# Five small reorderings in a split-precision attention kernel: a group mean, a whole tile, a bank, an unpack line and a bias product

### What does this kernel compute?

```python
def _L0_conv_ref(x, gn_w, gn_b, w_qkv, b_qkv, w_proj, b_proj):   # x: (8, 512, 1024) per call
    xn = _group_norm(xf, gn_w, gn_b)                              # 32 groups of 16 channels
    qkv = jnp.einsum('oc,bcl->bol', w_qkv, xn) + b_qkv[None, :, None]
    q, k, v = ...                                                 # 8 heads of 64
    weight = jnp.einsum('bct,bcs->bts', q * scale, k * scale)
    weight = jax.nn.softmax(weight, axis=1)                       # over t
    a = jnp.einsum('bts,bcs->bct', weight, v)
    return xf + jnp.einsum('oc,bcl->bol', w_proj, a) + b_proj
def _L1_attn_ref(x, W_qkv, b_qkv, W_out, b_out):                  # linear attention on tokens
    k = jax.nn.softmax(k, axis=-2)
    context = jnp.einsum('bhtd,bhtv->bhdv', k, v)
    out = jnp.einsum('bhtd,bhdv->bhtv', q, context)
    return out @ W_out.T + b_out
def _L1_ffn_ref(x, qidx, scales, W):
    w_lora = NF4_TABLE[qidx] * scales                             # 4-bit codes, blocks of 64
    return (x @ w_lora.T) @ W.T
x = _L0_conv_ref(x, ...); t = tokens of x
t = t + _L1_attn_ref(_ln_t(t), ...)
t = t + _L1_ffn_ref(_ln_t(t), ...)
```

### What does the change do?

The second group-mean product on TensorE goes ahead of the two chunk 1 products of the last prologue tile (K01). The whole part of input tile 0 is formed by DVE, between the statistics of chunk 3 and the deviations of the second half, and no longer by ACT. The first V tile goes to the bank of Q01 and the second to that of K01 (before: the other way round). In unit 8 the first of two unpack lines goes ahead of the subtraction of the maxima on GpSimd. The query bias product stands between the two pairs of context matrices.

```diff
--- before.py
+++ after.py
@@ -82,7 +82,7 @@
         _pair = max(_k, 0) // SC
         if _k == 2 * _duo - 1:
             _free = pv_banks(1 - _pair % 2)
-            if _k % SC == SC - 1:
+            if _k > 0 and _k % SC == SC - 1:
                 _turn = 1
             for _tile in _first + _second:
                 BANK_USERS.append((_tile, _free[_turn]))
@@ -170,7 +170,8 @@
 WARM_UP = (3, 2, 6)
 
 
-SCALED_BY_ACT = (0, 1, 2, 3, 7)
+SCALED_BY_ACT = (1, 2, 3, 7)
+SCALED_BY_DVE = (0, 4, 5, 6)
 GN_STEPS = 9
 
 
@@ -581,8 +582,9 @@
                 prologue([last], 0, n)
             for n in range(2):
                 prologue(three[:1], 1, n)
+            group_means(1)
+            for n in range(2):
                 prologue([last], 1, n)
-            group_means(1)
             for c in range(2):
                 prologue(three[1:], c, 0)
             group_spreads(1)
@@ -796,9 +798,9 @@
                     context(m)
             ffn_matrix(0)
             ffn_matrix(1)
-            for g in range(PAIRS // 2):
-                context_matrices(g)
+            context_matrices(0)
             query_bias()
+            context_matrices(1)
             ffn_matrix(2)
             ffn_matrix(3)
             for c in range(CH):
@@ -890,7 +892,7 @@
             for n in range(4):
                 xn_high(n)
             qk_weight_high(0, 0)
-            for n in range(4):
+            for n in range(1, 4):
                 xn_whole(n)
             act.wait_ge(gn_chain, 2 * GN_STEPS)
             for n in range(4, 8):
@@ -1169,7 +1171,7 @@
                 if n in SCALED_BY_ACT:
                     dve.wait_ge(x_scaled_act, SCALED_BY_ACT.index(n) + 1)
                 else:
-                    dve.wait_ge(x_scaled, n - 3)
+                    dve.wait_ge(x_scaled, SCALED_BY_DVE.index(n) + 1)
                 dve.wait_ge(xn_hi, n + 1)
                 nc.vector.tensor_tensor(xn[:, LO, c, cols(half)], xn_scaled[:, c, cols(half)], xn[:, HI, c, cols(half)].bitcast(F32),
                                         ALU.subtract).then_inc(xn_lo, 1)
@@ -1182,6 +1184,7 @@
             scale_and_shift(0)
             statistics(2)
             statistics(3)
+            xn_whole(0)
             deviations(1)
             split_qk_weight(0, 0)
             variances(1)
@@ -1589,13 +1592,15 @@
                             nf4_line_of(step)
                         if k in W_SUM:
                             w_sum(*W_SUM[k])
+                    elif k == SC:
+                        nf4_line_of(nf4_steps(k)[0])
                     shifts(k)
                 if k > 0:
                     scaled_values(k - 1)
                 if k % 2 == 1:
                     shifts(k)
                 if k < NF4_THIN_UNIT:
-                    for step in nf4_steps(k):
+                    for step in nf4_steps(k)[1 if k == SC else 0:]:
                         nf4_line_of(step)
                 if k in W_SUM and k % 2 == 1:
                     w_sum(*W_SUM[k])
```

### Where does the old version spend its time?

One profiled execution on the slowest core, in us unless ns is written; L12 is line 12 of the kernel. 1 busy time (PEld: TensorE's weight loads), 2 busy tenths in 40 slices (PEclk: granted clock), 3 DMA queues, 4 the chain that ended last, 5 costly groups with the idle time before them and its releaser, 6 DMA issues.

```text
span 355.4 us, 5340 instructions; the slowest of 8 cores (354.2 to 355.4 us)
## 1 busy us (share of the span) xinstructions
PE 338.9 (95%) x1820; PEld 231.3 (65%) x1820; DVE 263.8 (74%) x416; ACT 176.9 (50%) x423; POOL 171.2 (48%) x297
## 2 busy tenths in 40 slices
PE   0998999999999999999999999999999999999996
PEld 0875666575465555655344467788888778878775
DVE  2587666767788778678887499869994375489886
ACT  1677555543777668766766935603181332224200
POOL 0234244665677667686444414968650500048450
PEclk9999999999999999999999999999999999999999
DMA  7936000000006000000620023000012000000033
GB/s 188 326 137 240 1 2 0 1 2 0 0 2 238 2 0 3 1 0 2 236 61 1 2 95 143 0 0 2 0 29 91 2 3 0 0 0 2 0 118 120
DMA packets 5786, 18.19 MB, mean 51 GB/s; under 512 B 1024, under 2 KB 1536, under 8 KB 4864
## 3 DMA queue, kind: packets, MB, share of 16 engines
q1 hardware_dynamic: 5760, 17.86, 14.9%
HBM read 15.76 MB, written 2.10 MB: 50 GB/s over the span
## 4 chain that ended last, share of the span: by engine, by line
PE 72%; DVE 9%; POOL 7%; issue 6%; ACT 4%; DMA 2%; SPq 0%; POOLq 0%; DVEq 0%; ACTq 0%
PE fill L430 15%; PE scores L504 12%; PE pv_ps L430 12%; PE scores L430 11%; PE fill L517 8%; PE pv_ps L517 6%; POOL total L1633 5%; DVE neg_max L1075 2%; DMA x_in<-in_x 2%; ACT probs L912 2%; PE fill L484 2%; PE pv_ps L484 2%; DVE centred_t L1256 1%; PE pv_ps L685 1%; DVE scaled L1427 1%
## 5 line engine op out<-in xcount | busy, mean ns | idle before, releaser
L912 ACT ACTIVATE probs<-scores,neg_max 128x512 f32<-128x512 f32 x128 | 86.2, 686 | 53.0 <-DVE neg_max L1075 47.2
L1075 DVE TENSOR_REDUCE neg_max<-scores 128x2 f32<-128x1024 f32 x56 | 67.0, 1216 | 22.1 <-PE scores L504 22.0
L504 PE MATMUL scores<-qq,kk 64*128 64x512 f32 x384 | 53.7, 407 | 1.6 <-ACT probs L912 1.1
L504 PEld LDWEIGHTS scores<-qq,kk 64*128 64x128 f32 x384 | 33.8, 184 | 26.1 <-issue 13.4
L517 PE MATMUL pv_ps<-probs,vs 128*64 128x512 f32 x128 | 30.1, 601 | 0.8 <-POOL vs L1566 0.7
L1540 POOL TENSOR_TENSOR max_shift<-joint_max,neg_max 128x4 f32<-128x4 f32 x32 | 11.6, 361 | 38.1 <-DVE joint_max L1082 38.0
L517 PE MATMUL fill<-probs,vs 128*64 128x512 f32 x128 | 29.8, 600 | 0.1
L1633 POOL TENSOR_TENSOR total<-tok 128x512 f32<-128x512 f32 x4 | 6.9, 1715 | 41.4 <-DVE tok L1432 28.7
L430 PE MATMUL pv_ps<-xn,wqk 128*128 128x512 f32 x96 | 26.1, 397 | 0.5 <-ACT xn L876 0.5
L912 ACT ACTIVATION_READ_ACCUMULATOR probs<-scores,neg_max 128x1 f32 x128 | 25.9, 203 | 0.0
L1566 POOL TENSOR_TENSOR vs<-v_sb,factor 128x128 f32<-128x128 f32 x64 | 24.3, 400 | 2.5
(11 more groups left out here) (200 smaller groups left out, 672.7 us busy)
## 6 DMA issues: line engine op xcount, KB each, us to landing
x_in<-in_x SPq DMA_DIRECT2D x4, 512.0 KB, 7.2
raw_qk<-in_w_qk SPq DMA_DIRECT2D x8, 256.0 KB, 11.3
wkv_raw<-in_w_kv SPq DMA_DIRECT2D x1, 2048.0 KB, 9.2
x_res<-in_x SPq DMA_DIRECT2D x4, 512.0 KB, 6.8
out<-tok SPq DMA_DIRECT2D x7, 256.0 KB, 2.3
raw_v<-in_w_v SPq DMA_DIRECT2D x1, 1024.0 KB, 12.2
raw_p<-in_w_proj SPq DMA_DIRECT2D x1, 1024.0 KB, 8.2
nf_q<-in_qidx SPq DMA_DIRECT2D x1, 1024.0 KB, 10.1
```

What stands on the lines that cost most here:

```text
L504: mm = pe.matmul(s_ps[half][:, cols(h)], kk[rows, pair % 2, a, s * P:(s + 1) * P], qq[rows, pair % 2, m, cols(half)], start=(n == 0), stop ...
L912: nc.scalar.activation(probs[at][:, h, cols(half)], s_ps[half][:, cols(h)], ACT.Exp, bias=neg_max[:, at, half, h:h + 1], accum_out=row_sum ...
L1075: nc.vector.tensor_reduce(neg_max[:, k % DEEP, half, :], s_ps[half][:, :].rearrange("p (h n) -> p h n", h=2), AX_X, ALU.max, negate=True). ...
```

### How long did it take before?

| | before |
|---|---|
| time, median of 3 runs | 357.19 us (357.09 to 357.32) |
| profiled execution | 357.24 us, span 355.4 us |
| spans of the 8 cores | 354.2 to 355.4 us, granted clock 1.00 on each |
| PE busy | 338.9 us (95%) |
| DVE busy | 263.8 us (74%) |
| ACT busy | 176.9 us (50%) |
| POOL busy | 171.2 us (48%) |
| chain that ended last | PE 72%, DVE 9%, POOL 7%, issue 6%, ACT 4%, DMA 2% |
| unpack line on POOL (L1535) | 26 of the shape shown on the page, mean 662 ns |

### Faster or slower?

About level: a run takes 0.32% less time than it did.

| | before | after |
|---|---|---|
| median, runs on the same chip | 357.35 us | 356.19 us |
| ratio, 95% interval | | 0.9968 (0.9958 to 0.9978) |
| profiled execution, span of its slowest core | 357.24, 355.4 us (core 0) | 356.36, 354.5 us (core 4) |
| PE busy | 338.9 us (95%) | 339.8 us (96%) |

Single executions of kernels with and without the change ran at 383 to 403 us with the granted clock of one die's cores down to between 0.82 and 0.89 (401.81 us in one of the eight after), and the ratios leave them out. From the page of the kernel after: busy times, and the chain that ended last.

What follows compares the result with a forecast made beforehand. The prediction took PE to bound the kernel (busy 95% of the span, 72% of the chain of waits). Its terms, 0.5 + 0.6 + 0.4 = 1.5 us of 357.19, gave 355.7 us, range 355.1 to 356.6.

Steps and rivals of the forecast that it cites:

- the earlier mean product in the prologue: Group norm: mean product ahead of the last tile leaves less PE work before the spread product; an estimated 0.5 us.
- the earlier unpack line: Unit 9: one of POOL's two unpack lines fills earlier idle time, so DVE's wait for POOL's sum shrinks; 0.6 us.
- the bias product in a wait: Context matrices: the 0.6 us bias product fills PE's 0.44 us wait for WF to leave its bank; 0.4 us.
- weaker miss: Prologue: its gain ends at another wait before unit 1, leaving 356.2 us.
- The bank of the first V tiles: Before unit 1's scores: the earlier V tile mostly finds the next wait, for ACT's exponentials; 0.1 us at most.
- The whole tile on DVE: Prologue: the tile takes DVE about 0.5 us, free at 16.3; the mean product's DVE chain starts right after.
- The strongest way to slower: Unit 8's unpack line holds the shift, DVE's whole tile delays the deviations: 0.66 us lost, no prologue gain, 357.9 us.

### Why the prediction held, and which term of it was mis-sized

The forecast was 355.7 us (355.1 to 356.6), a gain of 1.5 us from three terms: 0.5 for the earlier mean product in the prologue, 0.6 for the earlier unpack line, 0.4 for the bias product in a wait. Measured were 356.19 us and a ratio of 0.9968 (0.9958 to 0.9978), a gain of 1.14 us. Two terms came, and the first came in part.

**The main cause of the gain** is two waits on the chain in the middle and towards the end of the kernel. Moving one 4-bit unpack line on GpSimd ahead of the maxima's subtraction in unit 8 cut DVE's wait for the sum in unit 9 from 0.87 to 0.29 us, as GpSimd has one line (0.62 us) ahead of that sum where it had two (1.31 us); the stretch around it shrank from 57.1 to 56.5 us on every core. Here the new place of the line is the cause: with it moved alone the kernel ran at a ratio of 0.9980 (0.9971 to 0.9990) to before, 0.7 us less. Moving the query bias product into PE's wait of 0.44 us for a bank shortened its stretch from 14.35 to 13.88 us on every core, and the part behind it kept its length (61.0 us). Together that is 1.05 us, and both terms (0.6 and 0.4 forecast) had the right mechanism and nearly the right size. Alone, the bias product's 0.47 us did not come clear of the scatter of timed runs (ratio 0.9994, 0.9984 to 1.0004); what shows it is the trace and the mean span of the eight cores over all executions, which fell by 0.34 us (0.21 to 0.47). The same mean fell by 0.59 us (0.48 to 0.70) with the unpack line alone.

**The mis-sized step** is the first term: that the earlier mean product brings 0.5 us to the prologue. On a core at full clock the mechanism was as told. With the mean product moved alone, the spread product came there 3.61 us after the first split product (TensorE's first product with the normalised input) instead of 4.04, because one more product and the mean itself run while PE waits for ACT's normalised input: in the old order two products stood 0.63 us apart there that otherwise follow every 0.23. But the gain, 0.43 us at most, is PE's idle time, and PE has it there only if its clock rose early enough. The granted clock rose between 12.3 and 16.2 us of the span in the profiled execution after (seven cores have the record), and the first split product started at 12.6 to 13.8 us. Where the clock rose 2 us or more after that product, the products followed one another every 0.43 us instead of 0.23, the same work filled PE without a gap, and both orders took the same time (4.21 us at a rise 2.1 us later, 4.33 at 2.4). Of the eight cores after the change two had the full 0.43 us, three had 0.2 to 0.35 us, and three had less than nothing against the old 4.04 us: 4.15 to 4.33 us. That loss is the late clock's and not the order's: the old order took 4.33 us too where the clock rose 2.4 us late, and it is chance that the one profiled execution before had no such core, as three other kernels in the old order had seven such cores of 24 (4.12 to 4.33 us). The time is that of the slowest core, and that was one of the three (354.5 us, spread product at 4.33). From before to after, on the slowest cores of the two executions: first product 0.10 us earlier, prologue 0.29 later, unit 9's stretch 0.57 shorter, the context stretch 0.47 shorter, in sum 0.85 us, where the spans differ by 0.88 us. The prediction took the warm, idle PE of the one core that it looked at (products of 0.47 us) for the state of all. In that same execution the first three products of two other cores lasted 0.76, 0.77 and 0.63 us (0.77, 0.76 and 0.63), and their spread products still came at 4.04 and 4.07 us, since the old order's wait took them up.

The forecast also had a weaker miss, that the prologue's gain ends at another wait before unit 1, leaving 356.2 us. The measured time is this number, but by luck, as its mechanism did not happen: behind the spread product no wait took anything back (to the first scores 9.99 to 10.03 us, from there to those of unit 2 11.97 to 11.99, before and after). What was missing was missing ahead of the spread product.

The Trainium skill, "TensorE: Matmul & The Clock Gate", Part 1, states that the lower clock is the default, that activity releases it, and that for one and the same kernel the moment of release varies from run to run. The traces agree: across the kernels with the ordinary warm-up, in which PE's work differs only behind the first five split products, the clock rose from 0.5 us before the first of these to 2.7 us behind it, and with a warm-up of five more products, begun earlier, it rose earlier on 14 of 16 cores (at 7.7 to 10.2 us of the span, where it was 12.3 to 17.1).

That the clock and not something else ate the prologue's gain was also tried from the other side. With a longer, earlier warm-up the old order's time stayed (ratio 1.0007, 0.9998 to 1.0016; 4.03 to 4.05 us on all cores). The new order then had 3.62 us on six of eight cores, and the two kernels lay 1.72 us apart in their medians, against 1.16 us without it. The intervals of these ratios are too wide to prove it, but the mean core spans of the two kernels lay 1.50 us apart (1.36 to 1.64; 1.40 without the cores with a mean granted clock of 0.995 or less), about the whole forecast sum, while the single changes alone make 0.28 us (mean product), 0.59 (unpack line) and 0.34 (bias product) with the ordinary warm-up, 1.21 us together. The distances on the timelines say the same.

**The bank of the first V tiles** was forecast at 0.1 us at most, since the scores behind it wait for ACT's exponentials anyway. With bank and whole tile changed alone the ratio was 1.0001 (0.9991 to 1.0012) and the second scores of unit 1 still started 6.11 us after the first scores. The step held. **The whole tile on DVE** was taken to run up to the moment when the deviations could start. In the kernel after it did on core 1 (tile 14.38 to 14.87 us, deviations at 14.95). It was off the path: with the mean product moved and the tile left on ACT the 3.61 us were reached all the same, and with the old place of the mean product DVE was idle for another 0.95 us behind the tile.

**The strongest way to slower**, an unpack line that holds the shift, did not happen: the line ran 0.62 us in POOL's idle time at 85.9 us.

How much of the prologue's gain reaches the time over many executions is known for the average core only: with the mean product moved alone the mean core span fell by 0.28 us (0.13 to 0.42) of the 0.43 possible. For the slowest core, which sets the time, the ratio of 0.9994 (0.9985 to 1.0003) leaves anything between 0.5 us and nothing. Open is also what decides when the clock rises on a core.

### What carries over to other kernels?

A reordering that fills an engine's wait is worth at most that wait, and it is worth it only on the cores that have it; look at all cores before it enters the sum, since the slowest sets the time. The length of the stretch is not enough for that: it was 4.03 to 4.07 us on all eight cores before, whether the first products lasted 0.47 or 0.77 us, as the wait hid the difference, and a change that fills the wait lays it bare. Near the start of a kernel compare the length of equal matmuls between cores: one at twice the spacing has a lower clock, and its PE is full where another's waits. In the middle of a steady pipeline a wait read on one core held on all eight here to 0.05 us, and two such terms added up as read.

### What did the runs show of the hardware that was not expected?

The moment at which TensorE's granted clock rose differed between cores of one execution by 4 us (12.3 to 16.2 us) although the same warm-up products ran on each. In the changed kernel with five more warm-up products it rose at 8.1 to 10.0 us, and on one core it fell again at 12.8 us, after a wait of 1.09 us between warm-up products and the mean product, and stayed at half until 19.6 us. That core's spread product came 5.59 us after its first product instead of 3.62, which cost the execution more (358.26 us against a median of 355.99) than the reordering in the prologue can win. In the kernel before with the same warm-up it rose at 7.7 to 10.2 us on six cores and only at 13.8 and 14.2 us on the two others, some 9.5 us after their first warm-up product.
